# Row maxima of an attention kernel turned head by head, into PSUM partitions 96 and 97, through a ring of three banks

## The chip, the cores and the metric

The kernel runs on one core of one Trainium2 chip. The metric is the device time in microseconds (us) of one execution. Engines: PE is TensorE (its weight loads are listed apart, as PEld), DVE is VectorE, ACT is ScalarE, POOL is GpSimd, SP issues the DMAs.

## The reference, cut to what matters

A normalised input of 4 images x 1024 tokens x 192 channels goes through attention with 12 heads of 16 channels and a relative position bias, and then through a quantised feed-forward part. Only the softmax of the attention bears on the change:

```python
attn = jnp.einsum('bqd,bkd->bqk', q, k) / np.sqrt(HD)
attn = (attn.reshape(b * NH, h, w, h, w) + rel_bias_h[:, :, :, :, None] + rel_bias_w[:, :, :, None, :]).reshape(b * NH, hw, hw)
attn = jax.nn.softmax(attn, axis=-1)
out = jnp.einsum('bqk,bkd->bqd', attn, v)
```

The softmax needs, for each head and each of 1024 queries, the maximum of a row of 1024 logits before any exponential of that row.

## The kernel before

The program has four stages: projection, bias tables, attention (`phase_attention`, which the change touches) and feed-forward. Attention runs over 12 **units**; a unit is four heads (`QUAD`) of one image. The operands of a unit are `mix_q` and `mix_k`: 128 rows of contraction that hold query and key parts, bias rows, and in rows 96 and 97 (`MAX_ROW`) of `mix_q` the negated row maximum of each query, as a high and a low fp16 part. So one matmul gives logit + bias - maximum.

A unit has 16 **steps** (`STEPS`): 2 halves of 512 queries x 8 tiles of 128 keys. In step n PE makes for each head j a score tile of 128 keys x 512 queries (`scores`, L931, PSUM `s_ps`), ACT takes two heads at a time through the exponential into `probs` (L1003), and PE multiplies by the values two steps later (`weigh`, L945, PSUM `o_ps`).

Beside this the maxima are made ahead of time, by a second set of matmuls. A **piece** (L910) is 128 queries x 512 keys of logits of one head, two or three matmuls into one bank of PSUM; DVE reduces it to 128 maxima (L1038). There are 64 pieces a unit, four a step, which run three steps and half a unit ahead of the scores. Within a step the order on PE is: piece 0, scores of heads 0 and 1, piece 1, scores of heads 2 and 3, piece 2, the weighing, piece 3. I call the pieces of the step before 0', 1', 2', 3'.

Pieces use a **ring of three banks**, `r_ps` (`RING = 3`), in turn. `wait_bank` makes PE wait until the use before of the same bank has been read: for a piece, until DVE has reduced it (`reduced`).

Four times a unit, in steps 2, 6, 10 and 14, the maxima of two heads (a `pair`) x 512 queries are complete. In the step before, DVE joins them and splits them into two fp16 parts (`join_max`, L1047 to L1050). Then, ahead of piece 0 of the step, PE turns them (`turn`, L921) so that queries lie along a row: eight matmuls against an identity, each of 128 columns, into partitions 0 and 1 of one bank of the same ring, written as fp16. ACT copies the 2 x 1024 values to rows 96 and 97 of `mix_q` (`row_max_in`, L1008), and POOL spreads them over the five variants of the operand (`spread_max`, L830). The bank is free when ACT has copied (`max_in`).

`assign` hands out the banks at build time. It starts each unit again with bank 0; a unit has 64 pieces and 4 turns, which is 68 uses. PE, DVE and ACT all work in the written order.

Of the kernel before, what the change touches and what calls it, by code (L numbers as in the profile page):

```python
# [15 lines left out]
F16 = mybir.dt.float16  # L16
BF16 = mybir.dt.bfloat16
ALU = mybir.AluOpType
ACT = mybir.ActivationFunctionType
AX_X = mybir.AxisListType.X  # L20

P = 128
# [5 lines left out]
QUAD = 4  # L28
# [5 lines left out]
GROUP = 512  # L34
TILES = GROUP // P
# [3 lines left out]
KT = SEQ // P  # L39
# [8 lines left out]
def need(eng, sem, value):  # L48

    if not isinstance(value, int) or value > 0:  # L50
        eng.wait_ge(sem, value)
# [71 lines left out]
class Operands(Keep):  # L123
# [16 lines left out]
    A_AT, MAX_ROW, B_AT = 4 * HD, 4 * HD + 2 * BLK, 4 * HD + 2 * BLK + 2  # L140
# [561 lines left out]
def phase_attention(nc, ops, ffn_in, out_dram):  # L702
# [3 lines left out]
    PIECES = QUAD * KT * 2  # L706
# [3 lines left out]
    with Phase(nc, "at") as ph:  # L710
# [73 lines left out]
        def assign(lag):  # L784
            free = list(range(RING))

            def take(*use):
                bank_of[use] = free.pop(0)
                before_of[use] = had.get(bank_of[use])
                had[bank_of[use]] = (use, lag)  # L790

            for n in range(STEPS):
                for half, pair in turned_at(n):
                    take("maxima", half * 2 + pair)
                    free.append(bank_of["maxima", half * 2 + pair])
                for at in pieces(n):
                    take("piece", at)
                    free.append(bank_of["piece", at])
# [4 lines left out]
        def r_bank(*use):  # L803
            return r_ps[bank_of[use]]

        def wait_bank(pe, unit, *use):

            (kind, i), lag = before_of[use]
            if kind == "piece" and not (unit.last and lag == 0 and i >= PIECES):
                need(pe, reduced, (unit.u - lag) * PIECES + i + 1)  # L810
            if kind == "maxima" and not (unit.last and lag == 0 and i < 2):
                need(pe, max_in, rows_in(unit.u - lag if i >= 2 else unit.u - lag + 1, i))
            if unit.last and lag == 0 and (kind == "piece" and i >= PIECES or kind == "maxima" and i < 2):
                pe.wait_ge(reduced, UNITS * PIECES)
                pe.wait_ge(max_in, rows_in(unit.u, 2 if use[0] == "maxima" else 3))

        def rows_in(u, i):

            return u * 4 + i + 1

        def max_rows(i):
            return r_bank("maxima", i)[:, :].bitcast(F16)[0:2, :]

        @block.gpsimd
        def _(pool):
            def spread_max(unit, half, pair):
                heads, cols = slice(2 * pair, 2 * pair + 2), slice(half * GROUP, (half + 1) * GROUP)
                rows = mix_q[unit.buf][MAX_ROW:MAX_ROW + 2, :, heads, cols]
                pool.wait_ge(max_in, rows_in(unit.u, half * 2 + pair))
                pool.tensor_copy(rows[:, 1:, :, :], rows[:, 0:1, :, :].to_broadcast([2, ops.VARIANTS - 1, 2, GROUP])).then_inc(max_spread, 1)  # L830

            def normalise(unit, half):
                pool.wait_ge(inv_spread, unit.u * 2 + half + 1)
                pool.tensor_tensor(out=o_sb[half][:, :], in0=o_sb[half][:, :], in1=inv_rows[:, :], op=ALU.mult).then_inc(norm_done, 1)  # L834

            ffn_in.clear(pool)
            pool.wait_ge(ffn_in.wp_zeroed, 1)
            ops.zero_max(pool, 1)
            for pair in range(2):
                spread_max(Unit(0, 0, 0), 0, pair)  # L840

            def emit(unit):
                spread_max(unit, 1, 0)
                if not unit.first:
                    pool.wait_ge(max_spread, unit.u * 4 + 3)
                    normalise(unit.after(-1), 1)
                    pool.wait_ge(norm_done, unit.u * 2)
                if unit.first:
                    pool.wait_ge(ops.last_stored, 32 * NQUAD)
                if unit.u + 2 < UNITS:  # L850
                    need(pool, pv_done, unit.u * STEPS)
                    ops.zero_max(pool, unit.after(2).buf)
                spread_max(unit, 1, 1)
                if not unit.last:
                    spread_max(unit.after(1), 0, 0)
                pool.wait_ge(max_spread, unit.u * 4 + (4 if unit.last else 5))
                normalise(unit, 0)
                if not unit.last:
                    pool.wait_ge(norm_done, unit.u * 2 + 1)
                    spread_max(unit.after(1), 0, 1)  # L860

            each_unit(pool, emit)
            normalise(Unit(UNITS - 1, BATCH - 1, UNITS - 1), 1)
# [37 lines left out]
        def _(pe):  # L901
# [13 lines left out]
            def turn(unit, half, pair):  # L915

                owner = unit if half == 1 else unit.after(1)
                pe.wait_ge(neg_done, (owner.u * 2 + half) * 2 + pair + 1)
                wait_bank(pe, unit, "maxima", half * 2 + pair)
                for t in range(2 * TILES):  # L920
                    last = pe.transpose(max_rows(half * 2 + pair)[:, t * P:(t + 1) * P], neg_max[half][:, pair * 2 * TILES + t, :], ident16[:, :])  # L921
                last.then_inc(max_rowed, 1)

            def scores(unit, n, j):
                half, kt = n // KT, TILE_ORDER[n % KT]
# [35 lines left out]
            def emit(unit):  # L961
                nxt = unit.after(1)
                for n in range(STEPS):
                    if n % KT == 2:
                        pe.wait_ge(max_spread, unit.u * 4 + (n // KT + 1) * 2)
                    todo = [at for at in pieces(n) if at < PIECES or not unit.last]
                    if PIECES in todo and unit.first:
                        pe.wait_ge(ops.hot_copied, 32)
                    if PIECES in todo:
                        pe.wait_ge(loaded[nxt.buf], (nxt.turn + 1) * (16 * N_LOADS))  # L970
                        pe.wait_ge(ops.max_zeroed, nxt.u + 1)
                    for half, pair in turned_at(n):
                        if half == 1 or not unit.last:
                            turn(unit, half, pair)

                    for j in range(QUAD):
                        for at in todo[BEFORE[j]:BEFORE[j + 1]]:
                            piece(unit, at)
                        if n % KT == 0 and j % 2 == 0:
                            pe.wait_ge(max_in, rows_in(unit.u, n // KT * 2 + j // 2))  # L980
                        scores(unit, n, j)
                    for at in todo[BEFORE[QUAD]:AFTER]:
                        piece(unit, at)
                    if n >= LAG:
                        weigh(unit, n - LAG)
                    elif not unit.first:
                        weigh(unit.after(-1), STEPS + n - LAG)
                    for at in todo[AFTER:]:
                        piece(unit, at)
# [7 lines left out]
        def _(act):  # L997
# [6 lines left out]

            def row_max_in(unit, half, pair):
                owner = unit if half == 1 else unit.after(1)
                act.wait_ge(max_rowed, rows_in(owner.u, half * 2 + pair))
                act.activation(mix_q[owner.buf][MAX_ROW:MAX_ROW + 2, 0, 2 * pair:2 * pair + 2, half * GROUP:(half + 1) * GROUP],  # L1008
                               max_rows(half * 2 + pair).rearrange("p (j t) -> p j t", j=2), ACT.Copy).then_inc(max_in, 1)

            def take_out(unit, half):

# [21 lines left out]
        def _(dve):  # L1034
# [5 lines left out]
            def join_max(unit, half, pair):  # L1040

                owner = unit if half == 1 else unit.after(1)
                rows, count = slice(pair * 2 * TILES, (pair + 1) * 2 * TILES), (owner.u * 2 + half) * 2 + pair + 1
                dve.wait_ge(reduced, owner.u * PIECES + half * (PIECES // 2) + (pair + 1) * (PIECES // 4))
                need(dve, max_rowed, rows_in(owner.u - 1, half * 2 + pair))
                halves = piece_neg[half][:, pair * (PIECES // 4):(pair + 1) * (PIECES // 4)].rearrange("p (r k) -> p r k", k=2)
                dve.tensor_tensor(row_neg[half][:, rows], halves[:, :, 0], halves[:, :, 1], ALU.min)  # L1047
                dve.tensor_tensor(neg_max[half][:, rows, 0], halves[:, :, 0], halves[:, :, 1], ALU.min).then_inc(neg_hi, 1)
                dve.wait_ge(neg_hi, count)
                dve.tensor_tensor(neg_max[half][:, rows, 1], row_neg[half][:, rows], neg_max[half][:, rows, 0], ALU.subtract).then_inc(neg_done, 1)  # L1050
# [463 lines left out]
```

## Time and profile before

| | before |
|---|---|
| median of 3 runs | 952.27 us (951.16 to 954.04) |
| profiled execution | 952.27 us |
| its span, first to last instruction | 950.2 us |
| PE busy | 832.3 us (88%) |
| DVE busy | 741.6 us (78%) |
| ACT busy | 556.5 us (59%) |
| POOL busy | 412.0 us (43%) |
| attention | from about 205 us to about 823 us of the span |

The page gives each engine's busy time, the span in 40 slices, the chain that ended last and the costliest groups of instructions. Views of the trace give single instructions in order of time, with the idle time before one in brackets and what ended it, and busy times of chosen stretches. In the view in order of time, instructions that follow each other are merged into one row with a count; the row's length is then from the first start to the last end. PE's matmuls overlap: a row of n matmuls is longer than n times their spacing.

### The profile page before, as it was taken

The page shows a single profiled execution, that of the slowest core. Times are in us where ns is not written, and L with a number is a line of the kernel's source. Part 1 is how long each engine was busy: PE and PEld are TensorE (multiplying, and loading weights), DVE is VectorE, ACT ScalarE, POOL GpSimd, SP SyncE. Part 2 cuts the span into 40 slices and gives each one's busy share as a digit, 9 for nine tenths or more (in the row PEclk, how much of TensorE's full clock was granted, in tenths as well). Part 3 has the DMA queues.
Part 4 walks back from the last instruction along what each step waited for, and adds up shares of the span by engine and source line. Part 5 has one row for each costly group of instructions (what it writes and reads, how often), then busy time and mean ns, then how long its engine had stood idle before and what let it go on. Part 6 is the DMA issues. An engine that isn't in the chain of part 4 may idle for free. (4 is left out here: it accounts for less than half of the span.)

```text
span 950.2 us, 15273 instructions
## 1 busy us (share of the span) xinstructions
PE 832.3 (88%) x5848; PEld 426.6 (45%) x5848; DVE 741.6 (78%) x1512; ACT 556.5 (59%) x606; POOL 412.0 (43%) x223
## 2 busy tenths in 40 slices
PE   4789478657999999999999999999999999678875
PEld 2465345323444444444444444444444442356643
DVE  7666455259899989998989898989898984179993
ACT  1332333011677777777777777777777778357663
POOL 1545803033635555555546363737363334023443
PEclk9899755557999999999999999999999999889885
DMA  6576449969993939393939393958577000342411
GB/s 150 166 229 215 151 166 212 226 230 208 191 156 76 190 82 198 75 194 79 201 67 206 65 210 76 198 88 187 99 171 115 12 12 14 125 144 73 133 34 50
DMA packets 65674, 130.05 MB, mean 137 GB/s; under 512 B 9465, under 2 KB 45306, under 8 KB 57146
## 3 DMA queue, kind: packets, MB, share of 16 engines
q1 hardware_dynamic: 65602, 129.08, 58.8%
q8 instruction: 46, 0.75, 0.4%
q14 instruction: 26, 0.21, 0.1%
HBM read 89.73 MB, written 34.60 MB: 131 GB/s over the span
## 5 line engine op out<-in xcount | busy, mean ns | idle before, releaser
L1038 DVE TENSOR_REDUCE at_piece_neg<-at_r_ps 128x1 f32<-128x512 f32 x768 | 483.1, 681 | 56.0 <-PE at_r_ps L910 52.8
L1003 ACT ACTIVATE at_probs<-at_s_ps 128x1024 f32<-128x1024 f32 x384 | 372.1, 1021 | 133.3 <-PE at_s_ps L931 132.1
L910 PE MATMUL at_r_ps<-op_mix_k,op_mix_q 128*128 128x256 f16 (+1 forms) x1920 | 283.5, 258 | 15.6 <-DVE at_piece_neg L1038 9.3
L910 PEld LDWEIGHTS at_r_ps<-op_mix_k,op_mix_q 128*128 128x128 f16 x1920 | 149.1, 99 | 282.1 <-DVE at_piece_neg L1038 193.3
L830 POOL COPY op_mix_q<-op_mix_q 2x4096 f16<-2x4096 f16 x48 | 172.6, 3596 | 230.3 <-ACT op_mix_q L1008 229.7
L931 PE MATMUL at_s_ps<-op_mix_q,op_mix_k 128*128 128x512 f16 x768 | 228.5, 381 | 1.0 <-ACT at_probs L1003 0.5
L945 PE MATMUL at_o_ps<-at_probs,op_v_u 128*32 128x512 f32 x1536 | 204.2, 604 | 0.0
L218 POOL MEMSET op_mix_q<- 2x10240 f32 x12 | 103.5, 8627 | 24.7 <-DVE op_v_u L1179 24.1
L931 PEld LDWEIGHTS at_s_ps<-op_mix_q,op_mix_k 128*128 128x128 f16 x768 | 73.9, 98 | 19.2 <-ACT at_probs L1003 10.3
L1008 ACT ACTIVATE op_mix_q<-at_r_ps 2x1024 f16<-2x1024 f16 x48 | 48.5, 1011 | 47.9 <-PE at_r_ps L921 47.9
L690 DVE TENSOR_TENSOR op_mix_q<-rb_b_ps,op_mix_q 128x512 f16<-128x512 f32 (+1 forms) x36 | 29.4, 862 | 58.9 <-ACT op_mix_q L677 58.9
L677 ACT ACTIVATE op_mix_q<-rb_b_ps 128x512 f16<-128x512 f32 (+1 forms) x36 | 24.7, 740 | 76.0 <-PE rb_b_ps L642 50.4
L834 POOL TENSOR_TENSOR at_o_sb<-at_o_sb,at_inv_rows 128x512 f32<-128x512 f32 x24 | 30.7, 1278 | 86.0 <-DVE at_inv_rows L1065 86.0
L642 PE MATMUL rb_b_ps<-op_mix_q,rt_col_table 128*128 128x128 f16 x192 | 45.3, 412 | 20.7 <-DVE op_mix_q L690 16.6
L542 ACT ACTIVATE op_mix_q<-op_mix_q 128x512 f16<-128x512 f32 x24 | 14.2, 622 | 61.3 <-DVE op_mix_q L516 61.3
L570 PE MATMUL pr_qk_ps<-op_mix_k,pr_w_qk 96*128 96x512 f32 x96 | 45.7, 629 | 2.4 <-DMA pr_b_v<-in_bv 2.4
L945 PEld LDWEIGHTS at_o_ps<-at_probs,op_v_u 128*32 128x32 f32 x1536 | 30.4, 108 | 34.0 <-issue 33.3
L1422 PE MATMUL ff_p_ps<-fi_wp_sb,op_mix_q 128*128 128x192 f32 x192 | 35.7, 346 | 8.2 <-POOL ff_ident L106 7.0
L1437 PE MATMUL ff_h_ps<-ff_y_t,wt_w_t 96*128 96x512 bf16 x96 | 34.3, 506 | 9.8 <-ACT ff_y_t L1402 9.0
L642 PEld LDWEIGHTS rb_b_ps<-op_mix_q,rt_col_table 128*128 128x128 f16 x192 | 23.9, 126 | 41.0 <-DVE op_mix_q L690 17.1
L1406 ACT ACTIVATE ff_hid<-ff_h_ps,op_mix_q,wt_s 128x512 f32<-128x512 f32 x48 | 35.0, 779 | 7.9 <-PE ff_h_ps L1437 6.6
L1422 PEld LDWEIGHTS ff_p_ps<-fi_wp_sb,op_mix_q 128*128 128x128 f32 x192 | 34.8, 206 | 10.7 <-POOL ff_ident L106 7.9
(119 smaller groups left out, 655.7 us busy)
## 6 DMA issues: line engine op xcount, KB each, us to landing
op_mix_q<-qk_parts SPq DMA_DIRECT2D x48, 640.0 KB, 11.2
op_mix_q<-bias_parts SPq DMA_DIRECT2D x120, 120.0 KB, 10.3
bias_parts<-op_mix_q SPq DMA_DIRECT2D x12, 1024.0 KB, 7.2
op_mix_q<-bias_parts SPq DMA_DIRECT2D x72, 128.0 KB, 10.1
qk_parts<-op_mix_q SPq DMA_DIRECT2D x24, 256.0 KB, 2.4
v_rows<-pr_v_st SPq DMA_DIRECT2D x8, 768.0 KB, 4.4
op_mix_k<-qk_parts SPq DMA_DIRECT2D x48, 128.0 KB, 13.1
op_v_u<-v_rows SPq DMA_DIRECT2D x12, 512.0 KB, 14.2
```

What stands on the lines that cost most here:

```text
L218: pool.memset(rows, 0.0).then_inc(self.max_zeroed, 1)
L570: last = pe.matmul(qk_ps[c][:, :], w_qk[:, h, c, :], x_t[g.s][:, h, :], start=(h == 0), stop=(h == 1))
L642: last = pe.matmul(b_ps[k % RING][:, j, :, :], tables.tab[t][:, part, GRID - 1 - at, :], rhs, start=(part == 0), stop=(part == 1))
L830: pool.tensor_copy(rows[:, 1:, :, :], rows[:, 0:1, :, :].to_broadcast([2, ops.VARIANTS - 1, 2, GROUP])).then_inc(max_spread, 1)
L910: last = pe.matmul(r_bank("piece", at)[:, first % GROUP:first % GROUP + n], mix_q[owner.buf][:, variant, j, qt * P:(qt + 1) * P], mix_k[ow ...
L931: last = pe.matmul(s_ps[pair][:, j % 2, :], mix_k[unit.buf][:, j, keys], mix_q[unit.buf][:, ops.VARIANT_OF[kt], j, queries], start=True, s ...
L945: last = pe.matmul(o_ps[j * SLOT:(j + 1) * SLOT, :], v_u[unit.buf][:, kt, j, :], probs[n % PRING][:, j, :], start=(at == 0), stop=(at == K ...
L1003: act.activation(probs[n % PRING][:, 2 * pair:2 * pair + 2, :], s_ps[pair][:, :, :], ACT.Exp).then_inc(exp_done, 1)
L1008: act.activation(mix_q[owner.buf][MAX_ROW:MAX_ROW + 2, 0, 2 * pair:2 * pair + 2, half * GROUP:(half + 1) * GROUP], max_rows(half * 2 + pai ...
L1038: dve.tensor_reduce(piece_neg[half][:, i:i + 1], r_bank("piece", at)[:, :], AX_X, ALU.max, negate=True).then_inc(reduced, 1)
L1406: act.activation(hid[:, t, :], h_ps[t % 3][:, :], ACT.Gelu, bias=b1_sb[:, t:t + 1], scale=wt.s1[:, t:t + 1]).then_inc(gelu_done, 1)
L1422: last = pe.matmul(p_ps[:, t, 0:C], att[g.s][:, quad, t * P:(t + 1) * P], wp_sb[:, quad, :], start=(quad == 0), stop=(quad == NQUAD - 1))
```

## The change

The maxima are turned into one bank per head where it was one bank per pair. `assign` takes two ring banks for each of the four turns, so a unit has 64 + 8 = 72 uses. In `turn`, the eight transposes become two groups of four ordinary matmuls with the same operands (`neg_max` as weights, the identity as moving data); they write fp32 into partitions 96 and 97 of the bank (`tile_position=(0, MAX_ROW)`), and each group waits for its own bank and signals for itself. `row_max_in` becomes two copies of 2 x 512 fp32 values, from partitions 96 and 97 to the same rows. The scores of the first step of a half wait for the copy of their own head, no longer for that of the pair. POOL and DVE wait for the second copy and the second group of a pair.

```diff
@@ assign @@
                 for half, pair in turned_at(n):
-                    take("maxima", half * 2 + pair)
-                    free.append(bank_of["maxima", half * 2 + pair])
+                    for j in (2 * pair, 2 * pair + 1):
+                        take("maxima", half * QUAD + j)
+                        free.append(bank_of["maxima", half * QUAD + j])
@@ wait_bank, rows_in @@
-            if kind == "maxima" and not (unit.last and lag == 0 and i < 2):
-                need(pe, max_in, rows_in(unit.u - lag if i >= 2 else unit.u - lag + 1, i))
+            if kind == "maxima" and not (unit.last and lag == 0 and i < QUAD):
+                need(pe, max_in, rows_in(unit.u - lag if i >= QUAD else unit.u - lag + 1, i))
...
-            return u * 4 + i + 1
-
-        def max_rows(i):
-            return r_bank("maxima", i)[:, :].bitcast(F16)[0:2, :]
+            return u * 2 * QUAD + i + 1
@@ spread_max (POOL) @@
-                pool.wait_ge(max_in, rows_in(unit.u, half * 2 + pair))
+                pool.wait_ge(max_in, rows_in(unit.u, half * QUAD + 2 * pair + 1))
@@ turn (PE) @@
-                wait_bank(pe, unit, "maxima", half * 2 + pair)
-                for t in range(2 * TILES):
-                    last = pe.transpose(max_rows(half * 2 + pair)[:, t * P:(t + 1) * P], neg_max[half][:, pair * 2 * TILES + t, :], ident16[:, :])
-                last.then_inc(max_rowed, 1)
+                for j in (2 * pair, 2 * pair + 1):
+                    use = ("maxima", half * QUAD + j)
+                    wait_bank(pe, unit, *use)
+                    for t in range(TILES):
+                        last = pe.matmul(r_bank(*use)[MAX_ROW:MAX_ROW + 2, t * P:(t + 1) * P], neg_max[half][:, j * TILES + t, :], ident16[:, :],
+                                         start=True, stop=True, tile_position=(0, MAX_ROW))
+                    last.then_inc(max_rowed, 1)
@@ emit (PE) @@
-                        if n % KT == 0 and j % 2 == 0:
-                            pe.wait_ge(max_in, rows_in(unit.u, n // KT * 2 + j // 2))
+                        if n % KT == 0:
+                            pe.wait_ge(max_in, rows_in(unit.u, n // KT * QUAD + j))
@@ row_max_in (ACT) @@
-                act.wait_ge(max_rowed, rows_in(owner.u, half * 2 + pair))
-                act.activation(mix_q[owner.buf][MAX_ROW:MAX_ROW + 2, 0, 2 * pair:2 * pair + 2, half * GROUP:(half + 1) * GROUP],
-                               max_rows(half * 2 + pair).rearrange("p (j t) -> p j t", j=2), ACT.Copy).then_inc(max_in, 1)
+                for j in (2 * pair, 2 * pair + 1):
+                    act.wait_ge(max_rowed, rows_in(owner.u, half * QUAD + j))
+                    act.activation(mix_q[owner.buf][MAX_ROW:MAX_ROW + 2, 0, j, half * GROUP:(half + 1) * GROUP],
+                                   r_bank("maxima", half * QUAD + j)[MAX_ROW:MAX_ROW + 2, :], ACT.Copy).then_inc(max_in, 1)
@@ join_max (DVE) @@
-                need(dve, max_rowed, rows_in(owner.u - 1, half * 2 + pair))
+                need(dve, max_rowed, rows_in(owner.u - 1, half * QUAD + 2 * pair + 1))
```

How the change moves PE's instructions at a turn. This is step 6 of the second unit, before: piece 3', the turn, pieces 0, 1 and 2 with the scores between them. `at_r_ps0` to `at_r_ps2` are the three banks of the ring, and in brackets stands what a matmul waits for.

```order
L910 MATMUL at_r_ps0<-op_mix_k2,op_mix_q2 128x256 [waits at_reduced]
L910 MATMUL at_r_ps0<-op_mix_k2,op_mix_q2 128x256
L921 MATMUL at_r_ps1<-op_ident16,at_neg_max1 2x128 [waits at_reduced,at_neg_done]
L921 MATMUL at_r_ps1<-op_ident16,at_neg_max1 2x128 x7
L910 MATMUL at_r_ps2<-op_mix_k2,op_mix_q2 128x128 [waits at_reduced]
L910 MATMUL at_r_ps2<-op_mix_k2,op_mix_q2 128x128
L910 MATMUL at_r_ps2<-op_mix_k2,op_mix_q2 128x256
L931 MATMUL at_s_ps0<-op_mix_q1,op_mix_k1 128x512 [waits at_exp_done]
L931 MATMUL at_s_ps0<-op_mix_q1,op_mix_k1 128x512
L910 MATMUL at_r_ps0<-op_mix_k2,op_mix_q2 128x256 [waits at_reduced]
```

The same place after the change:

```order
L908 MATMUL at_r_ps1<-op_mix_k2,op_mix_q2 128x256 [waits at_reduced]
L908 MATMUL at_r_ps1<-op_mix_k2,op_mix_q2 128x256
L921 MATMUL at_r_ps2<-op_ident16,at_neg_max1 2x128 [waits at_reduced,at_neg_done]
L921 MATMUL at_r_ps2<-op_ident16,at_neg_max1 2x128 x3
L921 MATMUL at_r_ps0<-op_ident16,at_neg_max1 2x128 [waits at_reduced]
L921 MATMUL at_r_ps0<-op_ident16,at_neg_max1 2x128 x3
L908 MATMUL at_r_ps1<-op_mix_k2,op_mix_q2 128x128 [waits at_reduced]
L908 MATMUL at_r_ps1<-op_mix_k2,op_mix_q2 128x128
L908 MATMUL at_r_ps1<-op_mix_k2,op_mix_q2 128x256
L932 MATMUL at_s_ps0<-op_mix_q1,op_mix_k1 128x512 [waits at_exp_done]
L932 MATMUL at_s_ps0<-op_mix_q1,op_mix_k1 128x512
L908 MATMUL at_r_ps2<-op_mix_k2,op_mix_q2 128x256 [waits at_max_in]
```

The order of the work is the same; what moved is the bank. Piece 0 now writes the bank that piece 3' has just been written to (`at_r_ps1` in the first row and after the turn), where before it wrote the bank of piece 2'. Pieces 1 and 2 wait for the two copies of ACT, where before piece 1 waited for DVE.

The second place is where a unit begins, on PE, before: piece 3' of the last step of a unit, then pieces 0 and 1 of step 0 of the next one.

```order
L910 MATMUL at_r_ps1<-op_mix_k2,op_mix_q2 128x256 [waits at_reduced]
L910 MATMUL at_r_ps1<-op_mix_k2,op_mix_q2 128x256
L910 MATMUL at_r_ps0<-op_mix_k2,op_mix_q2 128x128 [waits at_reduced]
L910 MATMUL at_r_ps0<-op_mix_k2,op_mix_q2 128x128
L910 MATMUL at_r_ps0<-op_mix_k2,op_mix_q2 128x256
L931 MATMUL at_s_ps0<-op_mix_q2,op_mix_k2 128x512 [waits at_exp_done,at_max_in]
L931 MATMUL at_s_ps0<-op_mix_q2,op_mix_k2 128x512
L910 MATMUL at_r_ps1<-op_mix_k2,op_mix_q2 128x256 [waits at_reduced]
```

And after:

```order
L908 MATMUL at_r_ps2<-op_mix_k2,op_mix_q2 128x256 [waits at_reduced]
L908 MATMUL at_r_ps2<-op_mix_k2,op_mix_q2 128x256
L908 MATMUL at_r_ps0<-op_mix_k2,op_mix_q2 128x128 [waits at_reduced]
L908 MATMUL at_r_ps0<-op_mix_k2,op_mix_q2 128x128
L908 MATMUL at_r_ps0<-op_mix_k2,op_mix_q2 128x256
L932 MATMUL at_s_ps0<-op_mix_q2,op_mix_k2 128x512 [waits at_exp_done,at_max_in]
L932 MATMUL at_s_ps0<-op_mix_q2,op_mix_k2 128x512 [waits at_max_in]
L908 MATMUL at_r_ps1<-op_mix_k2,op_mix_q2 128x256 [waits at_reduced]
```

Before, piece 1 of a new unit reused the bank of piece 3', two uses back (68 uses are no multiple of 3). After, it reuses that of piece 2', three uses back as everywhere else (72 is a multiple of 3).

## Rows read from the trace of the kernel before

**Rows 1.** The page: TensorE's granted clock in 40 slices of the span.

```profile
PEclk9899755557999999999999999999999999889885
```

**Rows 2.** Busy times of a stretch: the sixth unit, weighing start to weighing start.

```profile
core 0: us, PE busy (x) PEld busy (x) DVE busy (x) ACT busy (x) POOL busy (x), PEclk, DMA share, GB/s
489.38:538.53 49.15, 48.60 (x385) 22.19 (x385) 44.31 (x83) 36.05 (x39) 25.58 (x8) 1.00 0.68 138
```

**Rows 3.** In order of time, PE: weighing starts; start, length, engine, line, operation, count.

```profile
498.32 0.64 PE L945 MATMUL at_o_ps<-at_probs,op_v_u 128*32 128x512 f32 x4
501.81 0.64 PE L945 MATMUL at_o_ps<-at_probs,op_v_u 128*32 128x512 f32 x4
504.66 0.64 PE L945 MATMUL at_o_ps<-at_probs,op_v_u 128*32 128x512 f32 x4
...
529.05 0.64 PE L945 MATMUL at_o_ps<-at_probs,op_v_u 128*32 128x512 f32 x4
532.20 0.64 PE L945 MATMUL at_o_ps<-at_probs,op_v_u 128*32 128x512 f32 x4
```

**Rows 4.** In order of time, PE and ACT: the turn in step 6 of that unit.

```profile
499.32 0.39 PE L910 MATMUL at_r_ps<-op_mix_k,op_mix_q 128*128 128x256 f16 x2
499.64 0.61 PE L921 MATMUL at_r_ps<-op_ident,at_neg_max 128*2 128x128 f16 x8
500.19 0.40 PE L910 MATMUL at_r_ps<-op_mix_k,op_mix_q 128*128 128x128 f16 x3
500.29 1.01 ACT L1008 ACTIVATE op_mix_q<-at_r_ps 2x1024 f16<-2x1024 f16 x1 [0.73 <-PE at_r_ps L921]
500.42 0.59 PE L931 MATMUL at_s_ps<-op_mix_q,op_mix_k 128*128 128x512 f16 x2
500.85 0.38 PE L910 MATMUL at_r_ps<-op_mix_k,op_mix_q 128*128 128x256 f16 x2
```

**Rows 5.** In order of time, DVE: reductions of pieces 2' and 3' at a turn.

```profile
486.77 1.28 DVE L1038 TENSOR_REDUCE at_piece_neg<-at_r_ps 128x1 f32<-128x512 f32 x2
...
499.36 1.28 DVE L1038 TENSOR_REDUCE at_piece_neg<-at_r_ps 128x1 f32<-128x512 f32 x2
...
511.22 1.27 DVE L1038 TENSOR_REDUCE at_piece_neg<-at_r_ps 128x1 f32<-128x512 f32 x2
...
523.81 1.28 DVE L1038 TENSOR_REDUCE at_piece_neg<-at_r_ps 128x1 f32<-128x512 f32 x2
```

**Rows 6.** In order of time, PE: piece 0 behind the turns of steps 2, 10 and 14.

```profile
487.76 0.23 PE L910 MATMUL at_r_ps<-op_mix_k,op_mix_q 128*128 128x128 f16 x1
...
512.20 0.23 PE L910 MATMUL at_r_ps<-op_mix_k,op_mix_q 128*128 128x128 f16 x1
...
524.58 0.23 PE L910 MATMUL at_r_ps<-op_mix_k,op_mix_q 128*128 128x128 f16 x1
```

**Rows 7.** In order of time, step 13: two reductions, and the piece that waited for them.

```profile
519.76 1.25 DVE L1038 TENSOR_REDUCE at_piece_neg<-at_r_ps 128x1 f32<-128x512 f32 x2
521.07 0.23 PE L910 MATMUL at_r_ps<-op_mix_k,op_mix_q 128*128 128x128 f16 x1 [0.16 <-DVE at_piece_neg L1038]
```

**Rows 8.** In order of time, step 0 of the seventh unit, where one unit meets the next.

```profile
530.48 0.69 DVE L1038 TENSOR_REDUCE at_piece_neg<-at_r_ps 128x1 f32<-128x512 f32 x1 [0.36 <-PE at_r_ps L910]
530.50 0.59 PE L931 MATMUL at_s_ps<-op_mix_q,op_mix_k 128*128 128x512 f16 x2
531.23 0.39 PE L910 MATMUL at_r_ps<-op_mix_k,op_mix_q 128*128 128x256 f16 x2
```

**Rows 9.** In order of time, first unit: steps 5 and 6.

```profile
250.98 0.38 PE L910 MATMUL at_r_ps<-op_mix_k,op_mix_q 128*128 128x128 f16 x3 [1.23 <-issue]
...
254.02 0.69 DVE L1038 TENSOR_REDUCE at_piece_neg<-at_r_ps 128x1 f32<-128x512 f32 x1 [0.63 <-PE at_r_ps L910]
254.45 0.23 PE L910 MATMUL at_r_ps<-op_mix_k,op_mix_q 128*128 128x128 f16 x1
```

**Rows 10.** Groups of instructions, shapes apart: line, engine, operation, count, busy and mean ns.

```profile
L1015 ACT ACTIVATE at_o_sb<-at_o_ps 128x512 f32<-128x512 f32 x24 | 14.3, 597 | 1.5 <-PE at_o_ps L945 1.5
```

More of the change, by code:

```diff
@@ L810, in wait_bank @@
                 need(pe, reduced, (unit.u - lag) * PIECES + i + 1)
-            if kind == "maxima" and not (unit.last and lag == 0 and i < 2):
-                need(pe, max_in, rows_in(unit.u - lag if i >= 2 else unit.u - lag + 1, i))
-            if unit.last and lag == 0 and (kind == "piece" and i >= PIECES or kind == "maxima" and i < 2):
+            if kind == "maxima" and not (unit.last and lag == 0 and i < QUAD):
+                need(pe, max_in, rows_in(unit.u - lag if i >= QUAD else unit.u - lag + 1, i))
+            if unit.last and lag == 0 and (kind == "piece" and i >= PIECES or kind == "maxima" and i < QUAD):
                 pe.wait_ge(reduced, UNITS * PIECES)
-                pe.wait_ge(max_in, rows_in(unit.u, 2 if use[0] == "maxima" else 3))
+                pe.wait_ge(max_in, rows_in(unit.u, QUAD + 1 if use[0] == "maxima" else 2 * QUAD - 1))
         def rows_in(u, i):
-            return u * 4 + i + 1
-        def max_rows(i):
-            return r_bank("maxima", i)[:, :].bitcast(F16)[0:2, :]
+            return u * 2 * QUAD + i + 1
         @block.gpsimd
```

## The prediction

> **What bounds the kernel now.** I first looked at the clock row of the page [rows 1]: from the eleventh slice, at about 238 us, to the end of attention TensorE is granted its full clock, 2.4 GHz, so there every delay of PE counts at one speed. Then I took one unit as a whole [rows 2]: the sixth runs from the weighing at 489.38 to the same weighing of the next unit at 538.53, which is 49.15 us, and PE is busy for 48.60 of these. DVE is busy for 44.31, ACT for 36.05, POOL for 25.58. So PE bounds a unit, with 0.55 us of real gaps, and DVE is idle for 4.84 us of it. This does not make DVE harmless. The ring holds three banks, so PE can never be more than three pieces ahead, and where DVE is late in a step, PE stops although DVE has time to spare in the mean.
>
> The steps show this. Weighing starts stand 2.85 us apart in a plain step (501.81 to 504.66) and 3.49 us in one with a turn (498.32 to 501.81) [rows 3]. A turn thus costs 0.64 us of PE. The step where a unit begins takes 3.15 us (529.05 to 532.20), 0.30 more than a plain one, and one cause is visible there: piece 1 starts at 531.23, while the two scores ahead of it started at 530.50 [rows 8]. At another place [rows 4] the same pair of scores started at 500.42 and the piece behind it at 500.85, 0.43 later. So piece 1 could have run at 530.93, and waited 0.30. It waited for the reduction that ran from 530.48 to 531.17, which is that of piece 3' [rows 8]: the order of instructions shows both pieces on one bank, two uses apart.
>
> How long PE takes from the end of a reduction to the first matmul that waited for it stands in step 13 [rows 7]: the two reductions end at 519.76 + 1.25 = 521.01, the matmul starts at 521.07, so 0.06 us. The unit's start gives the same, 531.17 to 531.23 [rows 8].
>
> **The turn, and the new wait of piece 0.** The eight matmuls stay eight, with the same operands. In the trace they start at 499.64, and piece 0 behind them at 500.19 [rows 4]. Each takes about 0.055, so all eight 0.44, and some 0.10 passes on each side. After the change piece 0 writes the bank of piece 3', so it must wait until DVE has reduced that piece. Piece 3' is the last thing PE did ahead of the turn (499.32 in step 6), and DVE is one or more pieces behind. The cost of a turn is then: end of the reduction of 3', plus 0.06, minus where piece 0 starts now.
>
> - Step 2: reduction ends 486.77 + 1.28 = 488.05 [rows 5], piece 0 now at 487.76 [rows 6]: 488.11 - 487.76 = 0.35.
> - Step 6: 499.36 + 1.28 = 500.64 [rows 5], piece 0 now at 500.19 [rows 4]: 0.51.
> - Step 10: 511.22 + 1.27 = 512.49 [rows 5], now at 512.20 [rows 6]: 0.35.
> - Step 14: 523.81 + 1.28 = 525.09 [rows 5], now at 524.58 [rows 6]: 0.57.
>
> That is 1.78 us a unit. The second group of four waits for the reduction of piece 2', which ends one reduction earlier: in step 6 at 500.64 - 0.59 = 500.05 (two take 1.28 us, one by itself 0.69 [rows 5, 8]), against its own turn at 499.64 + 0.22 = 499.86. It starts some 0.25 late, but then needs 0.22 and the 0.10 behind it, and that ends at 500.43, still ahead of the 500.70 at which piece 0 may start. So this wait, and the second wait instruction itself, are hidden behind piece 0's; alone they would cost 0.25.
>
> Does PE win the time back? It has no slack of its own, since it is busy in all but 0.55 us of the unit. Its existing stops could shrink if DVE used the pause to catch up. The one in step 13 [rows 7], and one like it in step 5, come from work that DVE does behind a turn (turning and inverting the sums, joining the maxima), and at each turn DVE works off all it has before piece 0 is even computed. So the pause finds DVE with nothing to do. I take no refund. An upper bound for one is all real gaps of PE in a unit, 0.55 [rows 2], less the 0.30 of the unit's start: 0.25 a unit, 2.8 us in all.
>
> **The copies of ACT.** No copy of 2 x 512 is in the trace. The bounds are the ACT copy of 512 fp32 values a partition out of PSUM, 0.597 [rows 10], and the present one of 1,024, 1.01 [rows 4]. I take 0.60: the length along the partition is the same, and the source is PSUM in fp32 too. The first copy can start 0.22 ahead of today's 500.29 [rows 4], as its group is half the turn, so at 500.07; the copies then end at 500.67 and 501.27, where today's ends at 501.30. Piece 1 needs the first one at 500.85 + 0.51 = 501.36 [rows 4]. Piece 2 needs the second one a piece and two scores later, 0.23 and 0.43 on the same rows, so at 502.02. Both are covered. ACT comes out of the turn no later than now, and its next exponential waits for scores that are themselves 0.51 later. With 1.01 for each copy the second would end at 502.09 and hold piece 2 by 0.14 in step 6; in step 2, where piece 0 is only 0.35 later, by about 0.3, so some 0.8 a unit (twice 0.3, twice about 0.1) or 9 us in all. This is the upper bound, and I keep it for the range. POOL's spreading starts with the second copy and so keeps its distance to the steps that read it. The scores' waits for a single head fall in the first step of a half, two steps behind the last turn, and cost nothing.
>
> At one point a rule of the Trainium skill can be held against this. In the turn, about 0.10 us passes between piece 3' and the first transpose, and again ahead of piece 0 [rows 4]. The Trainium skill, in TensorEngine Tiling (Array Packing), Key Properties, says that changing the tiling mode drains the engine. By the rows today's transposes with two columns already pay these gaps, so the explicit tile position adds nothing; by the rule as a new cost it would be up to 0.20 a turn, which lies inside piece 0's wait.
>
> **The seam between units.** With 72 uses the ring closes: piece 1 of a unit waits for piece 2', whose reduction ended ahead of 530.48 [rows 8]. The 0.30 us go, in 11 seams: -3.3 us. Next late would be DVE, which has pieces 0 and 1 to reduce behind each other; it has them done before it is needed again in step 1, so I count the gain in full.
>
> **Sum.** Units 2 to 11: 10 x 1.78 = 17.8. The first unit starts behind a pause of 1.23 us in step 5, in which PE waits for no engine [rows 9]; I read it as the load of the next unit's operands. It swallows what is added before it, 0.57 at most in step 2 and about 0.2 at each of two turns ahead of the first unit. Its step 6 costs 254.02 + 0.69 + 0.06 - 254.45 = 0.32 [rows 9], steps 10 and 14 as elsewhere 0.35 + 0.57; together 1.24. The last unit has no pieces behind step 5, so only step 2 counts: 0.35. In all 17.8 + 1.2 + 0.35 - 3.3 = 16.1 us.
>
> The profiled execution took 952.27 us, 950.2 of it span, and is itself the median of the three runs. So 952.27 + 16.1 = **968.4 us**.
>
> **The rivals.**
>
> - *The pause is absorbed* (faster). If DVE were the bound of a unit, PE's pause at a turn would be spent waiting elsewhere anyway, and only the seam would remain: 952.27 - 3.3 = 949.0. It decides as soon as the stops of PE behind a turn are as long as the new ones. For it: PE's weight loads are listed as waiting for DVE again and again. Against it: those waits pass while PE's matmuls still run, and DVE is idle for 4.84 us a unit [rows 2]. The Trainium skill has a rule that would speak for this side, in Perfetto Trace Analysis, Matmuls: independent groups should rotate through different PSUM banks, so that emptying one overlaps the next group. Here the first head's copy does overlap the second head's group, but of a ring of three; it shortens ACT's part by 0.03 and takes the slack of piece 0. Chance 0.05.
> - *Slower by more: copies or release.* Two copies at 1.01 each give 968.4 + 9 = 977; a release that takes 0.15 instead of 0.06 us at 44 turns gives 972. Chance 0.10 together.
> - *The clock falls.* PE has 1.5 to 2 us more of gaps a unit. If the granted clock went to 1.2 GHz in the steps with a turn, each would take up to 3.5 us more, some 150 in all. Against it: the pause of 1.23 in the first unit, longer than any new one, lies in a stretch at full clock [rows 1, 9]. Chance 0.02.
> - *Nothing happens*: the reductions of 3' run earlier than I read, say. They cannot begin before the piece is there. Chance 0.02, at 951 to 953.
>
> **How the numbers follow.** The forecast has 0.81. Its own uncertainty: without the 0.06 release 44 turns give 2.6 less, feed-forward, whose clock changes between the levels [rows 1], may fall otherwise by some 2 us either way, and the copies may lie between their bounds. This gives 963.5 to 972, and with the second rival up to 977. The range 963.5 to 976 leaves out rivals one, three and four. Faster by over 0.3% (about what a measurement of this kernel can tell from no change): 0.05; within 0.3%: 0.02; slower: 0.93.
>
> **What would show it.** In the profile after, weighing starts in turn steps stand 3.84, 4.00, 3.84 and 4.06 us apart (now 3.49 to 3.51), plain ones still 2.85, and the unit takes 49.15 + 1.78 - 0.30 = 50.6. Piece 0 behind a turn starts 0.06 after a reduction ends. Step 0 takes 2.85. The copies take 0.60 and nobody waits for them but POOL. DVE's busy time is unchanged and PE's too, but for a few tenths. I am wrong if steps 5 and 13 get shorter, if piece 2 waits for ACT, or if the turn's groups take longer than 0.22 each.

## The result, and the profile after

The changed kernel takes 967.82 us (median of 4 runs, 964.85 to 968.34), the kernel before beside it 951.71 us. The ratio is 1.0164, with a 95% interval of 1.013 to 1.0199. The forecast was 968.4 us, slower than before. The profiled execution took 966.49 us with a span of 964.5, so between the two profiled executions lie 14.2 us, 1.9 less than the 16.1 I had summed.

One unit, again the sixth, weighing start to weighing start. The columns are the stretch, its length, and busy time and number of instructions of each engine; then the granted clock and the DMAs:

```profile
core 0: us, PE busy (x) PEld busy (x) DVE busy (x) ACT busy (x) POOL busy (x), PEclk, DMA share, GB/s
495.88:546.50 50.62, 49.15 (x385) 22.17 (x384) 44.37 (x83) 36.31 (x43) 25.56 (x8) 1.00 0.66 134
```

It takes 50.62 us where it took 49.15 [rows 2]: 1.47 more; the forecast was 1.48. DVE's work is the same (44.37 against 44.31), and the clock stays at its upper level. What grew is time in which PE is not busy, from 0.55 to 1.47 us, and PE's busy time by 0.55, which is no added work. A row of matmuls counts as busy until its last one ends (0.22 us for one that the next could follow after 0.055), and now this end passes at each turn while PE waits, in steps 6 and 14 once for each group.

The weighing starts around the turn of step 6, and around the step where the next unit begins, in order of time on PE:

```profile
504.82 0.64 PE L946 MATMUL at_o_ps<-at_probs,op_v_u 128*32 128x512 f32 x4
508.82 0.64 PE L946 MATMUL at_o_ps<-at_probs,op_v_u 128*32 128x512 f32 x4
511.67 0.64 PE L946 MATMUL at_o_ps<-at_probs,op_v_u 128*32 128x512 f32 x4
...
536.98 0.64 PE L946 MATMUL at_o_ps<-at_probs,op_v_u 128*32 128x512 f32 x4
539.82 0.64 PE L946 MATMUL at_o_ps<-at_probs,op_v_u 128*32 128x512 f32 x4
```

The step with the turn takes 4.00 us (it took 3.49 [rows 3]), the plain one behind it 2.85 as before, and the first step of a unit 2.84 where it took 3.15. The other three turn steps take 3.84, 3.84 and 4.07 us; forecast were 3.84, 4.00, 3.84 and 4.06.

Now the turn itself, in order of time, with PE, DVE and ACT. It answers to rows 4 and 5:

```profile
505.82 0.39 PE L908 MATMUL at_r_ps<-op_mix_k,op_mix_q 128*128 128x256 f16 x2
...
505.86 1.28 DVE L1040 TENSOR_REDUCE at_piece_neg<-at_r_ps 128x1 f32<-128x512 f32 x2
...
506.14 0.38 PE L921 MATMUL at_r_ps<-op_ident,at_neg_max 128*2 128x128 f16 x4
...
506.56 1.07 ACT L1010 ACTIVATE op_mix_q<-at_r_ps 2x512 f16<-2x512 f32 x2 [0.51 <-PE at_r_ps L921]
...
506.60 0.38 PE L921 MATMUL at_r_ps<-op_ident,at_neg_max 128*2 128x128 f16 x4
...
507.20 0.39 PE L908 MATMUL at_r_ps<-op_mix_k,op_mix_q 128*128 128x128 f16 x3 [0.22 <-DVE at_piece_neg L1040]
...
508.12 1.02 ACT L1004 ACTIVATE at_probs<-at_s_ps 128x1024 f32<-128x1024 f32 x1 [0.48 <-PE at_s_ps L932]
```

DVE's two reductions, of pieces 2' and 3', end at 505.86 + 1.28 = 507.14. Piece 0 starts at 507.20, 0.06 later, and the row names the reduction as what it waited for. The second group of four starts at 506.60, and not at 506.14 + 0.22 = 506.36: it too waits, for 2', and as forecast this is hidden, since it is over before 507.14. The two copies end at 507.63. The exponential starts at 508.12 and waits for the scores, not for ACT.

The groups of instructions that the change touches, shapes apart (count, busy time, mean ns, and idle time before them with its releaser):

```profile
L1040 DVE TENSOR_REDUCE at_piece_neg<-at_r_ps 128x1 f32<-128x512 f32 x768 | 483.6, 681 | 71.2 <-PE at_r_ps L908 71.2
...
L908 PE MATMUL at_r_ps<-op_mix_k,op_mix_q 128*128 128x128 f16 x768 | 108.0, 223 | 20.9 <-DVE at_piece_neg L1040 17.1 <-PEq L86 3.1 <-issue 0.7
...
L1010 ACT ACTIVATE op_mix_q<-at_r_ps 2x512 f16<-2x512 f32 x96 | 51.7, 583 | 38.8 <-PE at_r_ps L921 38.3
...
L921 PE MATMUL at_r_ps<-op_ident,at_neg_max 128*2 128x128 f16 x384 | 35.1, 221 | 2.6 <-DVE at_piece_neg L1040 0.3
```

DVE now idles 71.2 us ahead of its reductions, all for PE, where the page before has 56.0; and PE waits for DVE. Both sides wait more, while neither has more to do. That fits a ring that is too short; the experiments test it.

### The profile page after: what moved, and what is told of

It is laid out like the page before. It is cut to its first block and busy times, and to the rows that moved or that the text cites. A ratio compares the mean times of both kernels' runs of the same rounds, so it can differ in the third digit from the quotient of the medians.

```text
span 964.5 us, 15322 instructions
## 1 busy us (share of the span) xinstructions
PE 837.1 (87%) x5848; PEld 424.7 (44%) x5848; DVE 742.2 (77%) x1512; ACT 559.6 (58%) x654; POOL 410.9 (43%) x223
## 5 line engine op out<-in xcount | busy, mean ns | idle before, releaser
L1040 DVE TENSOR_REDUCE at_piece_neg<-at_r_ps 128x1 f32<-128x512 f32 x768 | 483.6, 681 | 71.2 <-PE at_r_ps L908 71.2
L1010 ACT ACTIVATE op_mix_q<-at_r_ps 2x512 f16<-2x512 f32 x96 | 51.7, 583 | 38.8 <-PE at_r_ps L921 38.3
L542 ACT ACTIVATE op_mix_q<-op_mix_q 128x512 f16<-128x512 f32 x24 | 14.2, 622 | 61.2 <-DVE op_mix_q L516 61.2
L463 POOL TENSOR_TENSOR op_mix_q<-op_mix_q 128x512 f16<-128x512 f32 x24 | 27.4, 1155 | 26.3 <-ACT op_mix_q L542 26.3
```

The lines of the kernel that those rows point to most:

```text
L1010: act.activation(mix_q[owner.buf][MAX_ROW:MAX_ROW + 2, 0, j, half * GROUP:(half + 1) * GROUP], r_bank("maxima", half * QUAD + j)[MAX_ROW:M ...
L1040: dve.tensor_reduce(piece_neg[half][:, i:i + 1], r_bank("piece", at)[:, :], AX_X, ALU.max, negate=True).then_inc(reduced, 1)
```

## The experiments

**e1, the ring alone.** The kernel before with its own transposes and its one copy; only a second bank is taken at each turn and left empty.

```diff
+                    take("held", half * 2 + pair)
+                    free.append(bank_of["held", half * 2 + pair])
                     take("maxima", half * 2 + pair)
...
+                wait_bank(pe, unit, "held", half * 2 + pair)
                 wait_bank(pe, unit, "maxima", half * 2 + pair)
```

> The kernel before with its fp16 transposes, its one bank of results and its one copy of 2 x 1024 a pair, but a second bank of the ring is held at each turn and left empty (68 uses a unit become 72). My theory (the added time is piece 0 waiting for the reduction of piece 3', because a turn takes two banks of three): as the changed kernel, 967.5 us, within 1; turn steps 3.84 to 4.07 us apart, the step where a unit begins 2.85. Rival (the time is in the new form: fp32 matmuls at partition 96, two groups, two copies): only the closed seam is left, 948.4 us, turn steps 3.49.

969.4 us, 1.02 of before (1.0183 to 1.0217), which is 1.9 above the 967.5 expected, where I had allowed 1. The weighing starts of the same two places, on PE:

```profile
505.62 0.64 PE L950 MATMUL at_o_ps<-at_probs,op_v_u 128*32 128x512 f32 x4
509.65 0.64 PE L950 MATMUL at_o_ps<-at_probs,op_v_u 128*32 128x512 f32 x4
...
537.86 0.64 PE L950 MATMUL at_o_ps<-at_probs,op_v_u 128*32 128x512 f32 x4
540.71 0.64 PE L950 MATMUL at_o_ps<-at_probs,op_v_u 128*32 128x512 f32 x4
```

The turn step takes 4.03, the first step of a unit 2.85. So the whole loss is there without fp32, without partitions 96 and 97, and without a second copy. A unit is even 0.12 us longer than after the change (50.74), 1.4 us in twelve, as here all eight transposes stand behind the wait for piece 2' and come out 0.03 us later than the reduction of 3' would let piece 0 go.

**e2, the seam alone.** The kernel before, but the ring runs on from unit to unit; 68 uses a unit stay.

```diff
-        assign(0)
+        order = list(bank_of)
+        for at, use in enumerate(order):
+            bank_of[use] = at % RING
+            before_of[use] = (order[at - RING], 1 if at < RING else 0)
...
-        def r_bank(*use):
-            return r_ps[bank_of[use]]
+        def r_bank(unit, *use):
+            return r_ps[(bank_of[use] + USES * unit.buf) % RING]
```

> The kernel before with nothing changed but the bank numbers: the ring runs on from unit to unit instead of starting at bank 0. My theory: piece 1 of a unit no longer waits for piece 3' of the unit ahead, 0.30 us in each of 11 units: 3.3 us less than before, 948.4 us; the step where a unit begins 2.85 us, all others as before. Rival (the wait only moves, as DVE is late next): the step 3.15 or a later one longer by as much, 951.7 us.

948.17 us against 950.38 before beside it, ratio 0.9975 (0.9963 to 0.9987). That is 2.2 us by the medians and 1.2 to 3.5 by the interval; expected were 3.3. In the trace the stop is gone and in units 2 to 12 nothing else moved (in the first one the pause of step 5 is 2.82 us, see the last section), 526.33 to 529.17 being the step where a unit begins:

```profile
526.33 0.64 PE L950 MATMUL at_o_ps<-at_probs,op_v_u 128*32 128x512 f32 x4
529.17 0.64 PE L950 MATMUL at_o_ps<-at_probs,op_v_u 128*32 128x512 f32 x4
```

**e3 and e4, the forms alone.** In e3 the kernel before copies in two halves; in e4 it writes its transposes to partitions 96 and 97 of the one bank.

```diff
@@ e3 @@
+                for j in range(2):
+                    last = act.activation(mix_q[owner.buf][MAX_ROW:MAX_ROW + 2, 0, 2 * pair + j, half * GROUP:(half + 1) * GROUP],
+                                          max_rows(half * 2 + pair)[:, j * GROUP:(j + 1) * GROUP], ACT.Copy)
+                last.then_inc(max_in, 1)
@@ e4 @@
-            return r_bank("maxima", i)[:, :].bitcast(F16)[0:2, :]
+            return r_bank("maxima", i)[:, :].bitcast(F16)[MAX_ROW:MAX_ROW + 2, :]
```

> The kernel before, with ACT's copy of 2 x 1024 values split into two of 2 x 512 out of the same bank; one signal, behind the second. The pair of copies should take some 1.17 us against 1.01. My theory (ACT's part of a turn is covered: piece 2, which needs the bank, comes at 501.50 and the copy would end at 501.46): no change, 950.4 us, within 0.7. Rival (the copies are on PE's path): 0.16 us at each of 46 turns, 958 us.

> The kernel before, with its eight fp16 transposes written to partitions 96 and 97 of the one bank instead of 0 and 1, and ACT reading them there. My theory (the place of the rows costs nothing, the transposes with two columns already pay the passage): no change, 950.4 us, within 0.7; turn steps 3.49. Rival (a place off partition 0 drains PE anew): up to 0.20 us at each turn, 959 us.

e3 takes 951.13 us, ratio 0.9998 (0.9988 to 1.0008); e4 takes 950.85 us, ratio 0.9996 (0.9983 to 1.0009). Both are no change, and their units take 49.15 us as before. The groups of copies, first of e3:

```profile
L1009 ACT ACTIVATE op_mix_q<-at_r_ps 2x512 f16<-2x512 f16 x96 | 50.9, 576 | 48.4 <-PE at_r_ps L921 48.3
```

and of e4:

```profile
L1008 ACT ACTIVATE op_mix_q<-at_r_ps 2x1024 f16<-2x1024 f16 x48 | 48.8, 1017 | 48.0 <-PE at_r_ps L921 48.0
```

A copy of 512 takes 576 ns from fp16 and 583 from fp32, and one of 1,024 takes 1,017 from partition 96 and 1,011 from partition 0.

**e5, the second group later.** The changed kernel, with the second group moved behind the scores of head 1, so that piece 0 again takes the bank of 2'.

```diff
+                        if j == 2:
+                            for half, pair in turned_at(n):
+                                if half == 1 or not unit.last:
+                                    turn(unit, half, pair, (1,))
```

> The changed kernel, with the second head's group of four moved from ahead of piece 0 to behind the scores of head 1, ahead of piece 1 (its bank is taken there too). Piece 0 then waits for piece 2' as before the change, and the second group for piece 3'. If every passage between these groups and the pieces costs 0.10 us on each side (two more passages a turn), and nothing else waits: turn steps of 3.69, 3.82, 3.69 and 3.91 us, 960 us in all. If the passages cost nothing (rival): turn steps near 3.5, 952 us. If the time is in the form and not in the order (second rival): 967.8.

960.14 us, ratio 1.0099 (1.0084 to 1.0114); turn steps of 3.69, 3.82, 3.69 and 3.90 us. PE at the turn of step 6:

```profile
503.06 0.38 PE L924 MATMUL at_r_ps<-op_ident,at_neg_max 128*2 128x128 f16 x4
503.51 0.40 PE L911 MATMUL at_r_ps<-op_mix_k,op_mix_q 128*128 128x128 f16 x3
503.74 0.59 PE L935 MATMUL at_s_ps<-op_mix_q,op_mix_k 128*128 128x512 f16 x2
504.27 0.38 PE L924 MATMUL at_r_ps<-op_ident,at_neg_max 128*2 128x128 f16 x4
504.58 0.39 PE L911 MATMUL at_r_ps<-op_mix_k,op_mix_q 128*128 128x256 f16 x2
```

This gives the passages a price of their own. Two scores take 0.43, so the group could start at 504.17 and starts at 504.27; it takes 0.22, and piece 1 follows at 504.58, 0.09 behind. About 0.1 us on each side, two more passages a turn. In steps 2 and 10 they are all that is left, 0.20 of the 0.35. In steps 6 and 14, where DVE is later, piece 0 also waits for 2': it starts 0.45 behind the first group (503.06 to 503.51), of which the group and its passage need 0.32. So of the 1.78 us a unit 1.12 stay, 0.80 for passages and 0.32 for waits.

**e6, a shorter reduction.** The changed kernel; DVE reads 256 of the 512 columns of the piece ahead of each turn, so that part of the maximum is left out.

```diff
+                before_turn = at % 4 == 3 and ((at - PIECES // 2) // PER_STEP - LEAD + 1) % STEPS in TURN_AT.values()
+                cols = GROUP // 2 if before_turn else GROUP
```

> The changed kernel, but DVE reduces only the first 256 of the 512 columns of the piece ahead of each turn (piece 3'), so part of the maximum is left out. A reduction of 256 columns should be 0.27 us shorter. My theory (piece 0 starts 0.06 us after the reduction of 3' ends): each of 44 turns 0.27 shorter, 11.8 us less than the changed kernel, 956 us; turn steps 3.57, 3.73, 3.57, 3.80. Rival (the turn's own groups or ACT's copies hold piece 0): 967.8, turn steps unchanged.

955.66 us, ratio 1.0049 (1.0032 to 1.0067), with turn steps of 3.57, 3.73, 3.57 and 3.80 us: each 0.27 shorter. The groups of reductions show the same difference, 681 - 412 = 269 ns:

```profile
L1042 DVE TENSOR_REDUCE at_piece_neg<-at_r_ps 128x1 f32<-128x512 f32 x720 | 454.7, 681 | 72.1 <-PE at_r_ps L908 72.1
...
L1042 DVE TENSOR_REDUCE at_piece_neg<-at_r_ps 128x1 f32<-128x256 f32 x48 | 19.8, 412 | 0.6 <-PE at_r_ps L908 0.6
```

So the length of this one reduction is in PE's time one to one. With e1 this shows the cause.

**e7, the stop in step 13.** e2 with the inversion of the first half's sums moved from the end of step 11 to the end of step 14.

```diff
-        INVERT_AT = (SUMS_AT[0] + 1, SUMS_AT[1] + 1)
+        INVERT_AT = (SUMS_AT[0] + 1, SUMS_AT[1] + 4)
```

> The kernel with the ring run on from unit to unit (as e2, 948.2 us), and DVE's inversion of the sums of the first half moved from the end of step 11 to the end of step 14. My reading of the stop in step 13 is that the turning of the sums, their inversion and the joining of the maxima come within three steps and make DVE late by more than the ring holds. Then the stop (3.18 against 2.84 us between weighing starts) goes, 0.33 in each of 12 units: 948.2 - 3.8 = 944.4 us. Rival (the stop is from the join alone): 948.2. Rival on the other side: the inversion behind the turn makes DVE late in step 15 or 1 instead, 948 to 950 us.

945.27 us, ratio 0.9938 (0.9921 to 0.9956). Weighing starts of steps 12 to 0:

```profile
515.88 0.64 PE L950 MATMUL at_o_ps<-at_probs,op_v_u 128*32 128x512 f32 x4
518.73 0.64 PE L950 MATMUL at_o_ps<-at_probs,op_v_u 128*32 128x512 f32 x4
522.22 0.64 PE L950 MATMUL at_o_ps<-at_probs,op_v_u 128*32 128x512 f32 x4
525.06 0.64 PE L950 MATMUL at_o_ps<-at_probs,op_v_u 128*32 128x512 f32 x4
528.10 0.64 PE L950 MATMUL at_o_ps<-at_probs,op_v_u 128*32 128x512 f32 x4
```

Step 13 is down to 2.85, so the inversion was what made the stop. But step 0 now takes 3.04, and a unit 48.68 against 48.83 in e2: of 0.33 us, 0.20 came back. Theory and second rival each had half of it. The median's 2.9 us less than e2 are more than the units explain (12 x 0.15 = 1.8). In the profiled execution of e7 the first unit has no pause in step 5, and that may be the rest (last section).

**e8, the same move in the changed kernel.**

> The changed kernel with the same move of the inversion (end of step 11 to end of step 14). If the stops behind a turn and the new waits at a turn are independent, as I took them: 3.6 us less than the changed kernel, 964 us, with step 13 at 2.84 and step 14 at 4.07 minus what DVE is earlier there. If DVE is earlier at the turn of step 14 too, up to 0.2 a unit more: 962 us. Rival (the pause at turns had already paid for the stop): 967.8.

963.29 us, ratio to before 1.0128 (1.0112 to 1.0144), 4.5 less than the changed kernel's median. Weighing starts of steps 12 to 0:

```profile
523.97 0.64 PE L946 MATMUL at_o_ps<-at_probs,op_v_u 128*32 128x512 f32 x4
526.82 0.64 PE L946 MATMUL at_o_ps<-at_probs,op_v_u 128*32 128x512 f32 x4
530.65 0.64 PE L946 MATMUL at_o_ps<-at_probs,op_v_u 128*32 128x512 f32 x4
533.50 0.64 PE L946 MATMUL at_o_ps<-at_probs,op_v_u 128*32 128x512 f32 x4
536.54 0.64 PE L946 MATMUL at_o_ps<-at_probs,op_v_u 128*32 128x512 f32 x4
```

Step 13 takes 2.85, step 14 3.83 instead of 4.07, step 0 3.04. The turns of steps 6 and 14 cost 0.2 more than those of 2 and 10 because DVE comes to them late; with the inversion gone from there, the turn of step 14 costs as much as the others.

**e9 and e10, towards a better kernel.** In e9 the inversion of e7 stands at the end of step 13, ahead of the turn. In e10 the other half's is moved likewise, to the end of step 5, and POOL's `normalise` of that half comes behind the spreading of the second pair.

```diff
@@ e9 @@
-        INVERT_AT = (SUMS_AT[0] + 1, SUMS_AT[1] + 4)
+        INVERT_AT = (SUMS_AT[0] + 1, SUMS_AT[1] + 3)
@@ e10 @@
-        INVERT_AT = (SUMS_AT[0] + 1, SUMS_AT[1] + 3)
+        INVERT_AT = (SUMS_AT[0] + 3, SUMS_AT[1] + 3)
```

> As e7 (ring run on, 945.3 us), but the inversion of the first half stands at the end of step 13, right ahead of the turn, where PE gives DVE 0.64 us; in e7 it stood behind the turn's pieces and a stop of 0.20 us came back in the step where a unit begins (3.04). My theory (a stop of PE comes where DVE's extra work exceeds what a step leaves it, and a turn step leaves it most): steps 13, 14 and 0 at 2.84, 3.49 and 2.84, 0.20 a unit less than e7, 943.0 us. Rival (the inversion then makes DVE late for the join's results or for piece 3 of step 14): as e7 or up to 948.

> As e9, and the inversion of the second half moved likewise from step 3 to the end of step 5, ahead of the turn of step 6; POOL normalises that half after it has spread the maxima of the second pair instead of before, so that its 8.6 us of clearing is not held up. If the stop in step 5 (3.25 against 2.84) is of the same kind: step 5 at 2.84, 0.41 in each of 11 units, 943.0 - 4.5 = 938.5 us. Rival (POOL's later store holds SP's loads, and PE waits for operands in step 5 or for the spreading in step 10): 943 or slower.

e9: 945.62 us, ratio 0.994 (0.992 to 0.996). Its units have no stop in steps 13 and 0 any more and take 48.48 us, 0.20 less than in e7, as expected; but the total is that of e7 and not 943.0. In its profiled execution the first unit lost more than that, from a pause in step 5:

```profile
250.72 0.59 PE L915 MATMUL at_r_ps<-op_mix_k,op_mix_q 128*128 128x128 f16 x3 [3.52 <-issue]
```

These three matmuls take 0.59 us where they take 0.38 elsewhere. Behind the pause TensorE's granted clock is at its lower level, in e9 from 250 to 256 us (first line; the column before the DMA share). Behind the 2.82 us of e2's pause it stays at the upper one (second line):

```profile
250.00:256.00 6.00, 5.28 (x22) 1.85 (x22) 2.08 (x3) 2.05 (x2) 1.85 (x1) 0.50 1.03 204
250.00:256.00 6.00, 6.00 (x51) 2.67 (x49) 4.68 (x7) 4.54 (x5) 3.17 (x2) 1.00 1.02 205
```

So steps 5 and 6 take 7.98 and 4.57 us, where the later units of e9 have 3.25 and 3.49: 5.8 us for a pause of 3.52. Whether the timed runs had such a pause as well, no profile shows; that part of e9 stays open.

e10: 938.94 us, ratio 0.9881 (0.9861 to 0.99), the fastest of all, and what theory said (938.5). Its sixth unit:

```profile
482.14:530.21 48.07, 48.07 (x386) 22.43 (x385) 44.17 (x83) 36.04 (x39) 25.49 (x8) 1.00 0.71 145
```

PE is busy in all of 48.07 us: twelve steps of 2.84 and four of 3.49, no stop left, with three banks.

## Why the prediction was right, and where a term was off

- **The bound.** PE bounds a unit, DVE only through the ring. e10 shows it: with DVE's work merely moved, PE's gaps go to nothing and DVE still idles 3.9 us a unit. The size of PE's slack was wrong, though: I took its idle time of 0.55 us a unit for all its stops. Between weighing starts they are 0.31 (the unit's start), 0.41 (step 5) and 0.34 (step 13), 1.06 in all, as the ends of matmuls that still run cover part of a stop. e10 takes 1.08 off a unit.
- **Piece 0 waits for 3'.** Terms 0.35, 0.51, 0.35, 0.57; measured 3.84 - 3.49 = 0.35, 0.51, 0.35 and 0.56 (4.07 - 3.51). Shown by e1 (the ring without the form), e6 (the reduction's length) and the row of piece 0. The release of 0.06 us was right.
- **The second group's wait is hidden.** Right, by the rows of the turn.
- **The copies.** 583 ns against 0.60 taken, and covered; e3 has the split alone at no cost. The upper bound of 1.01 was far off, and the 9 us it put on the range were not needed.
- **The seam.** 0.31 us a unit, as counted (3.15 to 2.84), in the change and alone in e2.
- **Passages.** The Trainium skill, in TensorEngine Tiling (Array Packing), Key Properties, says that a change of tiling mode drains the engine. The trace fits this, with about 0.1 us on each side of a group, but no run tells a drain from another cause. That the transposes before already paid it, so that the place of the rows adds nothing, is shown by e4.
- **No refund.** Right for the change as made: the steps with stops behind a turn still take 3.25 and 3.18. As a general claim it was too simple. e8 shows that the stop in step 13 and the cost of the turn in step 14 hang together, both through DVE's lateness. My upper bound for a refund, 0.25 us a unit, was too low as well: the two stops are 0.75.
- **The first unit.** Here a term of the sum failed. I took the end of the pause in step 5 as fixed and counted 1.24 us behind it. It is not fixed:

```profile
250.30 0.38 PE L908 MATMUL at_r_ps<-op_mix_k,op_mix_q 128*128 128x128 f16 x3 [0.65 <-issue]
```

The pause ended 0.68 us earlier than before (250.98 [rows 9]). So attention gained 15.4 us (its last weighing starts at 831.54 instead of 816.12), not 16.1. Another 1.1 of the 1.9 us that the profiled executions lack lie behind attention (133.0 us of span from that weighing to the end, before 134.1), which the change does not touch, in a stage whose granted clock changes level. That the medians differ by just 16.1 us is closer than the terms deserve.
- **The rivals.** Absorption, 949.0: e2 has this time, but only because nothing takes banks there. It named as its point that PE's stops behind a turn be as long as the new ones; they are 0.41 and 0.34 in two steps of sixteen. The clock did not fall: it stays at its upper level in the unit with all four waits. That a pause can lower it, e9 shows, behind 3.52 us; the longest new wait holds piece 0 back by 0.56.

## What to carry to other kernels

Count a PSUM ring in uses, and ask for each use which reader it waits for: one more bank taken at one place moves everything behind it one reader closer, and the price is the lateness of that reader, not the work added. Here splitting a buffer to overlap its emptying only cost, as the ring had no bank to spare; whether it pays with one more bank no run shows. Where DVE's extra work hurts, put it right ahead of the step in which PE is longest busy with something else; in e10 that was worth more (9 us) than the closed ring (2 to 3).

## What the runs showed of the hardware that I had not expected

The pause in the first unit's step 5 varies from one profiled execution to the next: none in e1, e5, e7 and e10, 0.65 us after the change, 1.23 before, 2.82 in e2, 3.52 in e9. The kernel waits there for the next unit's operands, but the profile names no releaser. Attention does not start at the same time either: its first weighing starts between 239.9 us (e2) and 243.6 (e1 and e5) of the span. In the eight executions with a pause it ends between 249.3 and 251.6, and in the two that start earliest, e2 and e9, it is longest. So a kernel that reaches step 5 sooner mostly waits longer there, and an estimate of a few tenths in front of such a pause is worth nothing. The runs of one kernel differ by 1 to 6 us; that this pause makes the difference is not shown. And a long pause can cost more than its length, through the clock (e9).
